# One kernel of four layers on one core: chunk fronts moved ahead, a feed-forward joined with the weight products, and a norm moved into the stage before

### What does this kernel compute?

```python
x = x + layernorm(scan(layernorm(x)))            # state-space scan, 4 heads, conv of 4 taps, gate silu(z)
x = x + layernorm(ffn(layernorm(x)))             # (silu(x W1') * (x W3')), Hadamard transform, W2'
x = x + layernorm(memory_attention(layernorm(x)))
x = x + layernorm(experts(layernorm(x)))         # h = x + attention(rmsnorm(x)); h + moe(rmsnorm(h))

def memory_attention(h):        # 3 steps, 8 heads, 256 memory rows
    Q, mn = layernorm(h) @ Wq.T, layernorm(memory)
    K, V = mn @ Wk.T, mn @ Wv.T                  # per head
    for _ in range(3):
        Q = entmax15(Q @ K.T * exp(log_beta)) @ V
    return Q @ Wo.T

def rmsnorm(x, w):
    return w * rsqrt(mean(x * x) + 1e-5) * x
```

### What does the change do?

In cycles that carry a feed-forward, the first two chunk fronts come earlier among its pairs, on TensorE, ScalarE and VectorE alike. The feed-forward of the last batch leaves the first layer's block and joins the keys, values and products in one block (`join_block`); the loads of the expert weights are now issued after it. In it the gate and the up tile alternate between two banks each, and the products between four banks instead of eight. The mean, variance and normed rows of the experts' first batch are computed in the last slots of the memory stage. Several buffers of the first layer and of the experts now share one arena in SBUF with `G1`, `G2` and `G3`. The arithmetic stays the same. The core of the diff:

```diff
                 convolve(b, 5)
-                hide(f, 3, 4, 5)
+                hide(f, 3)
                 chunk_sums(b, 0)
-                hide(f, 6, 7)
+                hide(f, 4, 5)
                 chunk_weights(b, 0)
+                hide(f, 6)
                 chunk_sums(b, 1)
+                hide(f, 7)
                 chunk_state(b, 0)
                 chunk_weights(b, 1)
...
                 conv_silu(b, 2)
                 open_gate(f, 2)
                 z_silu(b, 2, 3)
-                conv_silu(b, 3)
+                conv_silu(b, 3, 4)
                 open_gate(f, 3)
-                conv_silu(b, 4)
-                open_gate(f, 4)
                 conv_silu(b, 5)
-                open_gate(f, 5)
                 chunk_rows(b, 0)
-                open_gate(f, 6, 7)
+                open_gate(f, 4, 5)
                 chunk_decay(b, 0)
+                open_gate(f, 6)
                 chunk_rows(b, 1)
+                open_gate(f, 7)
                 chunk_decay(b, 1)
                 gate_square(b, 0)
...
                 project_z(b, 0, 1)
                 f_pair(f, 2)
                 project_z(b, 2, 3)
-                f_pair(f, 3, 4, 5)
+                f_pair(f, 3)
                 chunk_front(b, 0)
-                f_pair(f, 6, 7)
+                f_pair(f, 4, 5, 6)
                 chunk_front(b, 1)
+                f_pair(f, 7)
                 chunk_scan(b, 0)
                 chunk_front(b, 2)
                 chunk_scan(b, 1)
...
             pe.wait_ge(T["s_ssm"], 16 * len(LOAD_SSM))
             for b in range(B):
                 cycle(b)
-            pe.wait_ge(x_ready, at(B, TPB, 0))
-            f_columns(B - 1)
-            f_pair(B - 1, *range(HT))
-            for t in range(TPB):
-                f_rows(B - 1, t)
     return sems
 
 
 
-def memory_weights_block(nc, T):
...
 
+        def kv_bank(j, kind):
+
+            return (KEYS if kind == "k" else VALUES) + j % 2
+
+        def g_bank(n):
+            return G_AT + n % 4
+
+        def out_bank(t):
+            return t
...
+            f_row_stats()
+            memory_stats()
+            f_normed_rows()
+            memory_rows()
+            memory_values(0)
+            hide(0)
+            memory_values(1)
+            hide(1)
+            memory_values(2)
+            hide(2)
+            memory_values(3)
+            for j in range(3, HT):
+                hide(j)
+                product(2 * j - 5)
+            for t in range(TPB):
+                f_stats_out(t)
+                product(11 + 2 * t)
+                f_out(t)
+            for n in range(19, len(products), 2):
+                product(n)
...
+            for k in range(KD):
+                last = act.activation(f_xnT[:, k, :], bank[F_GATE + k][:], ACT.Copy)
+            last.then_inc(f_xnT_ready, 1)
+            act.wait_ge(mnT_in_psum, 1)
+            act.activation(mnT[:], bank[KEYS][:, 0:NMEM], ACT.Identity, scale=col("g_mem"),
+                           bias=col("b_mem")).then_inc(mnT_ready, 1)
+            open_gate(0)
+            memory_keys(0)
+            open_gate(1)
+            memory_keys(1)
+            open_gate(2)
+            memory_keys(2)
+            open_gate(3)
+            memory_keys(3)
+            for j in range(4, HT):
+                product(2 * j - 8)
+                open_gate(j)
+            for n in range(8, len(products), 2):
+                product(n)
...
+            def pair(j):
+
+                hs = slice(j * P, (j + 1) * P)
+                if j >= 2:
+                    pe.wait_ge(gate_ready, j - 1)
+                for k in range(KD):
+                    last = pe.matmul(bank[F_GATE + j % 2][:], w1[:, k, hs], f_xnT[:, k, :], start=k == 0, stop=k == KD - 1)
+                last.then_inc(gate_done, 1)
+                if j >= 2:
+                    pe.wait_ge(hidden_ready, j - 1)
+                for k in range(KD):
+                    last = pe.matmul(bank[F_UP + j % 2][:], w3[:, k, hs], f_xnT[:, k, :], start=k == 0, stop=k == KD - 1)
+                last.then_inc(up_done, 1)
...
+            def product(n):
+                G, h = products[n]
+                if n == 0:
+                    pe.wait_ge(kt_ready, NHM // 2)
+                    pe.wait_ge(vt_ready, NHM // 2)
+                elif n >= 4:
+                    pe.wait_ge(dve_out if n % 2 else act_out, (n - 4) // 2 + 1)
                 for piece in range(2):
                     lhs = (wq if G is G1 else VT)[:, h, piece * P:(piece + 1) * P]
                     rhs = wo[:, h, :] if G is G3 else KT[:, h, :]
-                    last = pe.matmul(bank[n % 8][:, piece * NMEM:(piece + 1) * NMEM], lhs, rhs, start=True, stop=True)
+                    last = pe.matmul(bank[g_bank(n)][:, piece * NMEM:(piece + 1) * NMEM], lhs, rhs, start=True, stop=True)
                 last.then_inc(g_done, 1)
...
+            pe.wait_ge(f_xn_ready, 1)
+            for k in range(KD):
+                for t in range(TPB):
+                    last = pe.transpose(bank[F_GATE + k][:, t * P:(t + 1) * P], xn[:, t, k * P:(k + 1) * P], ident[:])
+            last.then_inc(f_xnT_in_psum, 1)
+            pe.wait_ge(mn_ready, 1)
+            for r in range(KN):
+                last = pe.transpose(bank[KEYS][:, r * P:(r + 1) * P], mn[:, r, :], ident[:])
+            last.then_inc(mnT_in_psum, 1)
+            pe.wait_ge(f_xnT_ready, 1)
+            pair(0)
+            pe.wait_ge(mnT_ready, 1)
+            keys_and_values(0)
+            pair(1)
+            keys_and_values(1)
+            pair(2)
+            keys_and_values(2)
+            pair(3)
+            keys_and_values(3)
+            for j in range(4, HT):
+                pair(j)
+                product(2 * j - 8)
+                product(2 * j - 7)
+            for t in range(TPB):
+                f_rows(t)
+                product(8 + 2 * t)
+                product(9 + 2 * t)
+            for n in range(16, len(products)):
+                product(n)
...
+            def first_batch_stats():
+                dve.drain()
+                for t in range(TPB):
+                    dve.bn_stats(T["e_stats"][:, t, :], X[:, t, :])
+                dve.drain()
+                for t in range(TPB):
+                    last = dve.bn_aggr(T["e_mv"][:, t, :], T["e_stats"][:, t, :])
+                last.then_inc(T["s_e_stats"], 1)
+
+            def first_batch_rows():
+                dve.wait_ge(T["s_e_rms"], 1)
+                for t in range(TPB):
+                    last = dve.tensor_scalar(T["e_xr"][:, t, :], X[:, t, :], T["e_mv"][:, t, 0:1],
+                                             T["e_rms"][:, t:t + 1], ALU.subtract, ALU.mult)
+                last.then_inc(T["s_e_xr"], 1)
+
             for n in range(FIRST_SLOT, LAST_SLOT + 1):
+                if n == LAST_SLOT - 3:
+                    first_batch_stats()
+                if n == LAST_SLOT - 1:
+                    first_batch_rows()
...
+            def first_batch_norms():
+                var, rstd, rms, mv = (T["e_" + n] for n in ("var", "rstd", "rms", "mv"))
+                eps, half_neg = T["eps"][:, 0:TPB], T["half_neg"][:, 0:TPB]
+                pool.wait_ge(T["s_e_stats"], 1)
+                pool.tensor_tensor(var[:], mv[:, :, 1], eps, ALU.add)
...
+                pool.tensor_tensor(rms[:], rms[:], rstd[:], ALU.mult).then_inc(T["s_e_rms"], 1)
+
             for n in range(FIRST_SLOT, LAST_SLOT + 1):
+                if n == LAST_SLOT - 2:
+                    first_batch_norms()
...
-            row_stats(0)
-            rms_rows(0)
...
-            first_norms(0)
...
             def columns(b):
-                pe.wait_ge(R["xr"], b + 1)
+                if b:
+                    pe.wait_ge(R["xr"], b)
+                else:
+                    pe.wait_ge(T["s_e_xr"], 1)
                 to_columns(2).then_inc(R["xT_in_psum"], 1)
...
+        big = NHM * KN * NMEM
+        T["arena"] = keep.enter_context(nc.sbuf_tensor("arena", [P, 3 * big], F32))
         with ExitStack() as layer0:
-            place(layer0, ("w_in", "w_out") + LOAD_FFN)
+            place(layer0, LOAD_FFN)
             T["fly"] = layer0.enter_context(nc.sbuf_tensor("fly", [P, HT, D], F32))
-            load_block(nc, T)
-            if upto >= 1:
+            for name, shape in (("m_xn", (TPB, D)), ("f_stats", (TPB, 6)), ("f_mv", (TPB, 2)), ("f_var_eps", (TPB,)),
+                                ("f_rstd", (TPB,)), ("f_xnT", (KD, S)), ("f_act_gate", (2, S)),
+                                ("f_hidden", (HT // 2, S)), ("f_ostats", (6,)), ("f_omv", (TPB, 2)), ("f_ove", (TPB,)),
+                                ("f_ors", (TPB,)), ("f_onorm", (D,))):
+                T[name] = layer0.enter_context(nc.sbuf_tensor(name, [P, *shape], F32))
+            with ExitStack() as scan:
+                place(scan, LOAD_SSM)
+                load_block(nc, T)
                 done = layer0_block(nc, T, dram)
+            for i, pieces in enumerate((KD, KN, KN)):
```

(134 more changed lines are left out.)

165 lines of the change are left out of this document (92 added, 73 removed).

### Where does the old version spend its time?

The page is one execution under the profiler, slowest core; times in us unless marked ns, Lnnn a source line. Parts: engine busy times, 40 slices in busy tenths (PEclk is TensorE's granted clock), DMA queues, the critical chain, the costliest instruction groups (busy, mean ns, idle before and its releaser), DMA issues. The chain is left out here.

```text
span 1892.7 us, 25954 instructions
## 1 busy us (share of the span) xinstructions
PE 1621.5 (86%) x7554; PEld 1134.1 (60%) x7554; DVE 1379.2 (73%) x3613; ACT 1176.8 (62%) x2860; POOL 603.0 (32%) x1908
## 2 busy tenths in 40 slices
PE   5899999997656888978898779987769999999987
PEld 2545557474545667866687658766635556555554
DVE  6565746562348999999999999999635465776646
ACT  3242332421238999999999999999627566565630
POOL 3504224150034455555544555444220100101000
PEclk9699989988888889988999999988979999999989
DMA  5000000000300000000000000000000000000000
GB/s 221 1 1 1 1 1 1 1 1 1 106 1 1 1 1 1 1 1 1 1 1 1 1 1 1 1 1 1 1 0 1 1 1 1 1 12 1 12 1 23
DMA packets 6717, 19.23 MB, mean 10 GB/s; under 512 B 1072, under 2 KB 4144, under 8 KB 5296
## 3 DMA queue, kind: packets, MB, share of 16 engines
q1 hardware_dynamic: 6576, 17.58, 2.5%
HBM read 15.48 MB, written 2.10 MB: 9 GB/s over the span
## 5 line engine op out<-in xcount | busy, mean ns | idle before, releaser
L1422 ACT ACTIVATE mem_arena<-mem_arena,r_shift 128x256 f32<-128x256 f32 x864 | 385.1, 510 | 24.1 <-POOL r_shift L1361 24.0
L1192 DVE BATCH_NORM_STATS2 r_moments<-mem_arena 128x6 f32<-128x512 f32 x576 | 380.8, 691 | 11.3 <-ACT mem_arena L1422 8.2
L1501 PE MATMUL r_bank<-G,r_wT 128*128 128x256 f32 x1024 | 233.0, 386 | 4.6 <-ACT mem_arena L1422 4.4
L1501 PEld LDWEIGHTS r_bank<-G,r_wT 128*128 128x128 f32 x1024 | 195.8, 195 | 35.7 <-issue 9.1
L1517 PE MATMUL r_bank<-ident,mem_arena 128*128 128x128 f32 x576 | 111.4, 326 | 74.3 <-DVE mem_arena L1208 74.2
L1169 DVE MAX8 r_top<-r_bank 128x8 f32<-128x256 f32 x384 | 145.5, 406 | 18.7 <-PE r_bank L1501 18.5
L1511 PE MATMUL r_bank<-G,ident 128*128 128x256 f32 x384 | 142.9, 460 | 11.4 <-ACT r_wT L1448 11.2
L2058 ACT ACTIVATE e_rows_p<-e_seen,e_NM 128x512 f32<-128x512 f32 (+3 forms) x256 | 134.4, 558 | 29.5 <-DVE e_NM L1743 29.5
L1517 PEld LDWEIGHTS r_bank<-ident,mem_arena 128*128 128x128 f32 x576 | 81.7, 167 | 116.0 <-DVE mem_arena L1208 105.7
L1501 PE MATMUL r_bank<-G,r_xnT 128*128 128x256 f32 x512 | 121.2, 398 | 24.3 <-ACT mem_arena L1422 23.8
L1192 DVE BATCH_NORM_STATS2 r_moments<-r_u 128x6 f32<-128x512 f32 x192 | 130.0, 691 | 9.0 <-ACT r_u L1422 8.2
(11 more groups left out here) (294 smaller groups left out, 3251.3 us busy)
## 6 DMA issues: line engine op xcount, KB each, us to landing
w<-in_w SPq DMA_DIRECT2D x3, 1024.0 KB, 14.4
out_x<-X SPq DMA_DIRECT2D x4, 512.0 KB, 2.9
X<-in_x SPq DMA_DIRECT2D x1, 1536.0 KB, 11.6
w_in<-in_w_in SPq DMA_DIRECT2D x1, 1156.0 KB, 6.5
mem_arena<-in_wq SPq DMA_DIRECT2D x1, 1024.0 KB, 16.8
mem_arena<-in_wo SPq DMA_DIRECT2D x1, 1024.0 KB, 21.1
gate<-in_gate SPq DMA_DIRECT2D x1, 1024.0 KB, 7.8
up<-in_up SPq DMA_DIRECT2D x1, 1024.0 KB, 9.8
```

Source lines behind the costliest of these rows:

```text
L1192: last = dve.bn_stats(moments[:, a.lane, 2 * p:2 * p + 2, :].rearrange("p two c -> p (two c)"), u[a.lane][:, 2 * p:2 * p + 2, :].rearrange ...
L1422: last = act.activation(u[a.lane][:, h, :], u[a.lane][:, h, :] if k else scores[:, h, :], ACT.Relu, bias=shift[:, a.lane, h:h + 1])
L1501: last = pe.matmul(scores[:, h, :], lhs, (G1 if a.first else G2)[:, h, i, :], start=i == 0, stop=i == 1)
```

### How long did it take before?

| what | us |
|---|---|
| time, median of 3 (1889.83 to 1894.22) | 1893.75 |
| profiled execution: time, and span of its trace | 1894.52, 1892.7 |
| TensorE busy, share of the span | 1621.5, 86% |
| VectorE, ScalarE, GpSimd busy | 1379.2, 1176.8, 603.0 |
| first layer: last update of `x` from the scan ends | 429.4 |
| last feed-forward: first pair starts, last output tile's matmuls end | 437.3, 482.6 |
| last feed-forward: `x` final | 485.3 |
| keys and values: TensorE from, to; 32 matmuls, 9.00 busy | 497.0, 506.0 |
| 24 products: TensorE from, to | 506.9, 527.8 |
| memory stage: first instruction, last | 528.8, 1385.2 |
| experts: first instruction, first matmul | 1385.5, 1394.6 |
| a feed-forward pair (8 matmuls of 128x512), undisturbed | 3.43 |

### What happened to the run time?

| | before | after |
|---|---|---|
| time, median of 4 (lowest to highest) | 1891.79 (1888.88 to 1894.22) | 1848.89 (1844.72 to 1853.88) |
| profiled execution: time, span | 1894.52, 1892.7 | 1844.72, 1842.9 |

What follows compares the result with a forecast made beforehand. It took TensorE to bound the first layer, with the memory stage shared by all engines. Fronts 14 us, join 8 us and norms 9 us summed to 31 us, so 1863 us, 1848 to 1876 us in 8 cases of 10.

Steps and rivals of the forecast that it cites:

- the three steps: Earlier chunk fronts in the first layer 14 us, join before the memory stage 8 us, experts' norms 9 us.
- The mechanism of the fronts: First layer: four pairs (13.7 us) instead of two between front and scan cover its chain; wait and most slow clock go.
- Two terms of the fronts: First layer, last three cycles: about 2.5 us wait plus 3.5 us slow clock each, less table loads, 14 us in all.
- The join: Between first layer's attention and memory stage: second head, products' wait, output tail and some slow clock go; gain 8 us.
- The norms: Experts' entry: 8.7 us of TensorE's 12.11 us wait for the norm chain goes; gain 9 us in all.
- its other two terms: Norms: 1 us lost in the memory stage's tail; some slow matmuls behind the experts' entry may go, no size given.
- The loss in the memory stage: Norms placed in the memory stage's tail were to cost 1 us there.
- The way to the other side: First layer: table loads and earlier chain hold the single gate bank, TensorE waits, 12 us a cycle, 1900 us; slower: 0.02.

### Why was the prediction right, and where it was short?

The main cause of the 43 us is the place of the chunk fronts: moved alone into the kernel before, they make it 22 us faster (1869.45 us, ratio 0.9885). By the traces about a third of that is TensorE's wait before the first scan of three cycles (0.57 and 2.07 us in each, 7.9 us together), and two thirds, 14.4 us, are the lower clock at which it ran behind that wait. That the idleness there brought the lower clock is shown from both sides: with the old order and two matmuls of unused work in the wait, the granted clock stayed at 1.00 and the kernel was 11 to 13 us faster; with the new order and a wait of 1.7 us put back, 5.0 us in all, the clock fell to 0.50 again and the kernel was 20 us slower than the changed one.

The forecast of 31 us less was 12 us short. The measured time, 1848.89 us, was inside the stated range by 0.9 us only, so that the direction and the three steps held better than their sizes.

- **The mechanism of the fronts was right.** The prediction said that four feed-forward pairs between a chunk front and its scan cover the front's chain over the other engines, so that wait and slow stretch go. They are gone in all three cycles.
- **Two terms of the fronts were mis-sized.** The prediction put 2.5 us of wait and 3.5 us of slow clock on each of three cycles, 18 us, and took 4 us off for more table loads of ScalarE; measured are 22.4 us between the traces. The waits were 7.9 us against its 7.5 us. The slow clock was 14.4 us against its 10.5 us: the three stretches lasted about 7, 16 and 10 us and cost 3 to 7 us each. It showed no working for its 3.5 us, and its own rows spoke for more: a granted clock of 0.83 over 50 us in the third cycle is 8.5 us of lost clock, 0.80 over 20 us in the fourth is 4.0 us. The table loads did grow (12 instead of 6 in these cycles, of 1.28 us each) but took nothing that the cycles show: from the kernel with two matmuls in the wait to the changed one the three cycles shrink by 7.8 us, as much as the waits were. The Trainium skill, "ScalarE: Activation LUTs", section "What ACT_TABLE_LOAD costs", measures about 1283 ns for such a load, and the trace has 1283 ns as well.
- **The join came out as forecast by the traces, but no run has it alone.** 8 us were forecast for joining the last feed-forward with keys, values and products, 9.5 us were measured between the traces. The wait for the first normed rows (7.86 us) and the stop of all engines for the DMA issues (7.68 us) stayed, as it said, and the new wait for the last hidden tile is 1.38 us (forecast 1.7 us). From the kernel with the fronts alone to the one with fronts and join but the norms late are 13 us by the medians, give or take some 7 us. The prediction counted about 74 us of matmuls in this stretch, where the trace of before has TensorE busy for 77.05 us; the 8 us do not hang on that.
- **The norms were right at the entry of the experts**, 8.7 us forecast and 8.9 us measured; its other two terms, 1 us lost in the memory stage and slow matmuls gone behind it, don't add up to its 9 us without 1.3 us that it gave no number. The loss in the memory stage was wrong: with the norms inside, the stage took 849.3 us, with them put back at the start of the experts 852.7 us, partly because a group of matmuls ran at the upper clock (3.69 us against 5.38 us). How much of this an ordinary execution has is open, as the medians of these two kernels differ by 7.3 us, less than the entry alone. And the first matmuls of the experts stayed slow: eight transposes take 1.94 us before and after. In the changed kernel with the wait put back into the first layer they took 1.06 us, so this differs between executions.
- **Most of the last 4.1 us of the difference of the traces is not the change's.** Behind its first transpose the experts' block took 498.2 us in the profiled execution of before and 494.5 to 495.0 us in the four other kernels that have the norms at its start (fronts alone, the two with matmuls in the wait, norms put back). The changed kernel has 494.1 us, so that 0.4 to 0.9 us are left for the change.
- **The way to the other side did not come.** It was that the single gate bank and the extra table loads stall TensorE in every cycle. Between the second pair of a cycle and the output tiles of its scan the trace of after shows no wait of TensorE; what is left elsewhere in the cycle is 0.3 to 1.3 us at a time, where it was 0.3 to 1.0 us before.

The 1.4 us by which the memory stage with late norms is still shorter than that of before are within what the stage differs by between kernels that have it unchanged (853.7 to 855.6 us). The sum of the two parts run apart (fronts 22 us, join and norms 17 us) and that of the whole (43 us) agree within their intervals.

### What carries over to other kernels?

A wait of TensorE of 2 us in the middle of dense matmuls can be worth more than 2 us: in the first layer it cost 2.65 us a cycle by itself and 3 to 7 us more by the lower clock behind it. Look at the granted clock in narrow windows behind each wait, and price the whole stretch up to where it is 1.00 again, in every repetition, not in one. Where such a wait can't be removed by another order, even unused matmuls in it can pay: two of 128x512 did here, and five, which made the scan 2.1 us later each time, still did. And take nothing off for added work on an engine before the trace shows that the bounding engine would wait for it: six more table loads cost nothing here.

### What did the runs show of the hardware?

The length of the slow stretch behind the same wait differs: 7, 16 and 10 us in the three cycles of one execution, and the clock does not always fall at once (0.81 in the window from 165 us, 0.50 from 167 us, after a wait that ended at 164.69 us). Waits of 0.27 to 1.35 us in the cycles 2 to 4 of the first layer left the clock at 1.00. Waits of 1.63 to 2.08 us there, nine in three kernels, were each followed by the lower level. At the end of the memory stage the length of the wait does not decide it: one of 2.15 us in the changed kernel and one of 2.91 us in the kernel with the norms late left the clock at 1.00, one of 2.13 us in the latter and one of 2.99 us in the former did not. The Trainium skill, "TensorE: Matmul & The Clock Gate", section "HAM oscillation — how this bites in real kernels", describes a kernel whose every group of matmuls starts at the lower clock behind a wait, so that the transition is paid once per group. The three cycles of before and of the run with the wait put back agree in that each paid again; the waits of the memory stage that left the clock at 1.00 do not.
